# Sandwich block: moved weight loads, a split first tile, V copied by ScalarE, other banks for one transpose turn, a cut last tile

## The diff under test

1. Tile 0 of x is loaded in two halves of 1024 columns, and the statistics of a half wait for that half alone.
2. The order in which weight loads are released changes. Role A: both halves of V's weights after tile 0 of x (before: tiles 1 and 2), K's after tile 1 (before: 3), Q's after tile 2 (before: 4). Role B: both halves of V's after tile 2 (before: 1 and 2); K and Q as before.
3. In the prologue ScalarE copies V out of PSUM; before, VectorE did.
4. The part of the output projection for tile 1 that runs in attention takes its two banks in another order.
5. `h2_turn(0)`, in the middle of tile 2 of the output projection, transposes through banks 4 and 5; before through banks 0 and 1. The other turns keep their banks.
6. The last tile of the last pass is computed as two halves of 256 columns in two banks, and scaled and counted half by half.

```diff
--- before.py
+++ after.py
@@ -187,6 +187,7 @@
         self.plan_loads()
         self.bf = [[] for _ in range(8)]
         self.x_in, self.x_mv, self.x_cast, self.x_sq = {}, {}, {}, {}
+        self.x_part = {}
         self.h1_v, self.h1_s, self.h1_tr = {}, {}, {}
         self.p_tok, self.av_tok, self.avn_tr, self.gat_tok = {}, {}, {}, {}
         self.o_done = range(14)
@@ -394,13 +395,19 @@
         w = [self.x_cast[t - 4]] if t >= 4 else []
         if t == 4:
             w.append(self.x0_half)
-        self.x_in[t] = self.q.dma("Y", self.xin[t % 4][:, :],
-                                  self.d["x"][t], w)
+        n = 2 if t == 0 else 1
+        self.x_part[t] = [self.q.dma(
+            "Y", self.xin[t % 4][:, D // n * i:D // n * (i + 1)],
+            self.d["x"][t][:, D // n * i:D // n * (i + 1)], w)
+            for i in range(n)]
+        self.x_in[t] = self.x_part[t][-1]
 
     def x_stats(self, t):
 
         x, st, mv = self.xin[t % 4], self.k["st"][t % 2], self.k["mv"][t % 4]
-        ta = self.stats(st, [(x[:, 512 * j:512 * j + 512], [self.x_in[t]])
+        part = self.x_part[t]
+        ta = self.stats(st, [(x[:, 512 * j:512 * j + 512],
+                              [part[j * len(part) // 4]])
                              for j in range(4)], mv)
         self.x_sq[t] = self.spread(mv, [ta, self.c_tok])
 
@@ -510,8 +517,12 @@
         dst = self.V[g % 2][:, 2 * t0:2 * (t0 + n), 0:128]
         src = self.bank(b, 256 * n).rearrange("p (t c) -> p t c", c=128)
         free = self.tok.get(("V_done", g - 2))
-        ev = self.q.do("V", lambda e: e.tensor_copy(dst, src),
-                       [t, free, self.ones_tok])
+        if g > 0:
+            ev = self.q.do("V", lambda e: e.tensor_copy(dst, src),
+                           [t, free, self.ones_tok])
+        else:
+            ev = self.q.do("S", lambda e: e.copy(dst, src),
+                           [t, self.ones_tok])
         self.bf[b] = [ev]
         self.tok["v_mm", g] = t
         self.tok["proj_end"] = t
@@ -744,13 +755,16 @@
     def gen_o(self):
 
 
-        for kc in self.o_done:
-            for c in (2, 3):
-                self.mm(self.bank(4 + c)[:, :], self.gat[:, kc, 128:256],
-                        self.wo_at[kc][:, 512 * c:512 * c + 512],
-                        kc == 0, False, [self.ct("wo", kc), self.gat_tok[kc]]
-                        + (self.bf[4 + c] if kc == 0 else []))
-                yield 512
+        c0 = self.ring[self.ring_at % 2] - 4
+        c1 = 5 - c0
+        order = [(kc, c0) for kc in range(4)] + [(kc, c1) for kc in range(4)]
+        order += [(kc, c) for kc in self.o_done[4:] for c in (c0, c1)]
+        for kc, c in order:
+            self.mm(self.bank(4 + c)[:, :], self.gat[:, kc, 128:256],
+                    self.wo_at[kc][:, 512 * c:512 * c + 512],
+                    kc == 0, False, [self.ct("wo", kc), self.gat_tok[kc]]
+                    + (self.bf[4 + c] if kc == 0 else []))
+            yield 512
 
     def attention(self):
         us = self.units()
@@ -804,8 +818,9 @@
         self.ring, self.ring_at = [6, 7], 0
         ng = len(r.GROUPS)
         after = {}
-        for key, t in ((("v", 0, 0), 1), (("v", 0, 1), 2), (("k", 0), 3),
-                       (("q", 0), r.Q0 and 8 or 4), ("gate", r.Q0 and 9 or 5),
+        for key, t in ((("v", 0, 0), r.Q0 and 2), (("v", 0, 1), r.Q0 and 2),
+                       (("k", 0), r.Q0 and 3 or 1), (("q", 0), r.Q0 and 8 or 2),
+                       ("gate", r.Q0 and 9 or 5),
                        (("k", 1), r.NK - 2), (("q", 1), r.NK - 1),
                        (("v", 1, 0), r.NK - 1), (("v", 1, 1), r.NK - 1)):
             after.setdefault(t, []).append(key)
@@ -832,6 +847,7 @@
         work = chain()
         per = 128 * KC * (r.NK + r.NQ) // r.NK
         debt = 0
+        weights(0)
         self.x_stats(0)
         self.x_norm(0)
         self.scale(0)
@@ -907,7 +923,7 @@
             done = {}
             for n, (kc, c) in enumerate(order):
                 if t == 2 and n == 2 * KC:
-                    self.h2_turn(0)
+                    self.h2_turn(0, 4)
                 if t == 0 and c == 0:
                     self.cast_to("wo", kc)
                     if kc % 3 == 2 and self.small:
@@ -926,7 +942,7 @@
             if t in (1, 2):
                 self.cast_to(("wg", "wu")[t - 1], 0)
             if t > 1:
-                self.h2_turn(t - 1)
+                self.h2_turn(t - 1, 4 * ((t - 1) % 2))
             self.o_norm(t, sb, done)
 
     def o_norm(self, t, sb, done):
@@ -964,11 +980,10 @@
         if t + 2 < r.NQ:
             self.load_xb(t + 2, [self.spill[t], th])
 
-    def h2_turn(self, t):
+    def h2_turn(self, t, sb):
 
         q = self.q
         h2 = self.h2b[t % 2]
-        sb = 4 * (t % 2)
         for half in range(2):
             b = sb + half
             for k in range(8):
@@ -1055,7 +1070,7 @@
         for n, (i, g) in enumerate(early):
             ready = self.ffn_mm(i, g)
             if n == turn_at:
-                self.h2_turn(r.NQ - 1)
+                self.h2_turn(r.NQ - 1, 0)
             self.ffn_act(i, g, ready)
         self.tok["o_rest"] = [self.h2_tr[r.NQ - 1], *self.spill.values()]
         self.ring, self.ring_at = [0, 1, 2, 3, 4, 5, 6, 7], 2 * ni
@@ -1155,13 +1170,18 @@
         q, r = self.q, self.r
         self.f_free, self.out = {}, {}
         for t in range(r.NQ):
-            b = (bank0 + t) % 8
-            for i in range(ITN):
-                m = DC * WDS + i // 2
-                w = [self.ct("wd", m)] + (self.bf[b] if i == 0 else [])
-                tk = self.mm(self.bank(b)[:, :], self.hdn[:, t, i, :],
-                             self.wd[m % WES][:, 512 * (i % 2):][:, 0:512],
-                             i == 0, i == ITN - 1, w, tok=(i == ITN - 1))
+            cut = 512 if t < r.NQ - 1 else 256
+            tks = []
+            for h in range(512 // cut):
+                b = (bank0 + t + h) % 8
+                for i in range(ITN):
+                    m = DC * WDS + i // 2
+                    w = [self.ct("wd", m)] + (self.bf[b] if i == 0 else [])
+                    tk = self.mm(self.bank(b)[:, 0:cut], self.hdn[:, t, i, :],
+                                 self.wd[m % WES][:, 512 * (i % 2) + cut * h:]
+                                 [:, 0:cut],
+                                 i == 0, i == ITN - 1, w, tok=(i == ITN - 1))
+                tks.append((b, tk))
             if t < r.NQ - 1:
                 self.load_y(t, [tk])
             if t > 0:
@@ -1169,14 +1189,18 @@
             if t == 1:
                 self.load_y(r.NQ - 1, self.out[0])
             f, mv, st = self.f[t % 2], self.k["mv"][t % 4], self.k["std"]
-            ev = q.do("V", (lambda f=f, b=b: lambda e: e.tensor_tensor(
-                f[:, :], self.bank(b)[:, :], self.k["ds2"][:, :], ALU.mult))(),
-                [tk, self.ds_tok[DC], self.ds_tok[DC + 1],
-                 self.f_free.get(t - 2)])
-            self.bf[b] = [ev]
-            for j in range(2):
-                tb = q.do("V", (lambda t=t, j=j, f=f: lambda e: e.bn_stats(
-                    st[:, t, DC + j, :], f[:, 256 * j:256 * j + 256]))(), [ev])
+            for h, (b, tk) in enumerate(tks):
+                c = slice(cut * h, cut * h + cut)
+                ev = q.do("V", (lambda f=f, b=b, c=c, cut=cut: lambda e: e.tensor_tensor(
+                    f[:, c], self.bank(b, cut), self.k["ds2"][:, c],
+                    ALU.mult))(),
+                    [tk, self.ds_tok[DC], self.ds_tok[DC + 1],
+                     self.f_free.get(t - 2)])
+                self.bf[b] = [ev]
+                for j in range(h, h + cut // 256):
+                    tb = q.do("V", (lambda t=t, j=j, f=f: lambda e: e.bn_stats(
+                        st[:, t, DC + j, :], f[:, 256 * j:256 * j + 256]))(),
+                        [ev])
             ta = q.do("V", (lambda t=t, mv=mv: lambda e: e.bn_aggr(
                 mv[:, 0:2], st[:, t, :, :].rearrange("p a b -> p (a b)")))(),
                 [tb])
```

## The program it belongs to

```python
def attn(x, q_w, k_w, v_w, o_w, gate_w, gate_b):   # 16 heads of 128
    q, k, v = proj(q_w), proj(k_w), proj(v_w)      # x @ w.T, split in heads
    scores = where(causal, q @ k.T / sqrt(128), -1e30)
    av = softmax(scores) @ v
    out = av * sigmoid(q @ gate_w.T + gate_b)
    return out @ o_w.T
def ffn(x, gate_w, up_w, down_w, gate_s, up_s, down_s):
    hdn = silu((x @ gate_w.T) * gate_s) * ((x @ up_w.T) * up_s)
    return (hdn @ down_w.T) * down_s
# x: (4, 2048, 2048) float32; inner width of the FFN 5632
x = x + layernorm(attn(layernorm(x)))
x = x + layernorm(ffn(layernorm(x)))
```

## Baseline

| | us |
|---|---|
| time, median of 3 (lowest to highest) | 1715.67 (1714.37 to 1716.13) |
| time of the profiled execution | 1717.66 |
| its span, slowest core (core 6, role A) | 1715.9 |
| spans of the role A cores 0, 2, 4, 6 | 1714.6, 1712.6, 1713.4, 1715.9 |
| spans of the role B cores 1, 3, 5, 7 | 1710.0, 1711.7, 1712.7, 1711.5 |
| TensorE matmul (PE) busy, core 6 | 1661.5 (97%) |
| VectorE (DVE) busy | 552.1 (32%) |
| ScalarE (ACT) busy | 369.2 (22%) |

### Its profile

How to read it: one execution, slowest core, us unless ns; L and a number is a source line. 1 busy time by engine, 2 the same in 40 slices (tenths; PEclk the granted TensorE clock), 3 DMA queues, 4 the chain that set the end, 5 groups by cost and what they waited for, 6 DMA issues and landing times.

```text
span 1715.9 us, 29179 instructions; the slowest of 8 cores (1710.0 to 1715.9 us)
## 1 busy us (share of the span) xinstructions
PE 1661.5 (97%) x11759; PEld 1108.6 (65%) x11820; DVE 552.1 (32%) x1222; ACT 369.2 (22%) x617; POOL 127.6 (7%) x245
## 2 busy tenths in 40 slices
PE   3999999999999899999999999999999999999996
PEld 3677677777765445666666666666666788888742
DVE  5555565555563565111111111111111011111254
ACT  3543434444343223111111111111111000000022
POOL 0000000000000000000000000000002111111000
PEclk9999999999999999999999999999999999999998
DMA  9634333433323336344334433443346454444476
GB/s 245 116 62 87 63 64 74 89 59 62 63 38 99 123 147 163 66 74 74 63 61 74 75 62 62 74 74 62 62 74 119 85 71 71 72 72 71 78 222 196
DMA packets 44348, 153.14 MB, mean 89 GB/s; under 512 B 5168, under 2 KB 6320, under 8 KB 39600
## 3 DMA queue, kind: packets, MB, share of 16 engines
q0 software_dynamic: 34704, 102.81, 35.5%
q1 hardware_dynamic: 9504, 48.38, 8.6%
HBM read 235.09 MB, written 18.87 MB: 148 GB/s over the span
## 4 chain that ended last, share of the span: by engine, by line
PE 93%; DMA 3%; DVE 2%; issue 1%; ACT 0%; DVEq 0%; ACTq 0%; SPq 0%; POOLq 0%
PE psum L358 92%; PE psum L363 1%; DMA xin<-x_l 1%; DMA a_wb<-wq_d 1%; DVE st L388 1%; DMA a_yb<-y_d 0%; DVE a_xb L944 0%; DVE a_Bb L550 0%; DVE a_V L513 0%; DVE a_yb L1205 0%; DVE psum L631 0%; ACT a_yb L1199 0%; ACT a_absq L533 0%; DVE a_yb L1210 0%; ACT a_h1b L418 0%
## 5 line engine op out<-in xcount | busy, mean ns | idle before, releaser
L358 PE MATMUL psum<-a_h2T,a_fw 128*128 128x384 bf16 x4128 | 671.3, 326 | 0.0
L358 PEld LDWEIGHTS psum<-a_h2T,a_fw 128*128 128x128 bf16 x4128 | 403.9, 98 | 266.8
L358 PE MATMUL psum<-a_wd,a_hdn 128*128 128x256 bf16 (+1 forms) x2764 | 344.6, 288 | 0.4
L358 PEld LDWEIGHTS psum<-a_wd,a_hdn 128*128 128x128 bf16 x2772 | 271.2, 98 | 73.5
L358 PE MATMUL psum<-a_h1T,a_wb 128*128 128x384 bf16 x1536 | 292.2, 326 | 2.5 <-DMA a_wb<-wq_d 0.6
L1035 DVE SCALAR_TENSOR_TENSOR a_hdn<-psum,cf,a_sg 128x384 bf16<-128x384 f32 x132 | 81.5, 618 | 594.4 <-PE psum L358 589.6
L1026 ACT ACTIVATE a_sg<-psum,cf 128x384 bf16<-128x384 f32 x132 | 76.5, 580 | 592.5 <-PE psum L358 592.5
L358 PEld LDWEIGHTS psum<-a_h1T,a_wb 128*128 128x128 bf16 x1536 | 145.4, 98 | 85.0 <-issue 0.9
L638 ACT ACTIVATE a_P<-psum 128x512 bf16<-128x512 f32 x192 | 109.5, 570 | 236.4 <-DVE psum L631 230.8
L358 PE MATMUL psum<-a_wb,a_h1T 128*128 128x256 bf16 x1152 | 148.9, 275 | 5.5 <-DMA a_wb<-wv_d 5.5
L631 DVE TENSOR_TENSOR psum<-psum,a_Bb 128x128 f32<-128x128 f32 (+3 forms) x225 | 108.0, 480 | 59.8 <-PE psum L358 59.7
(11 more groups left out here) (84 smaller groups left out, 852.3 us busy)
## 6 DMA issues: line engine op xcount, KB each, us to landing
a_fw<-wg_d POOLq DMA_DIRECT2D x43, 512.0 KB, 5.2
a_fw<-wu_d POOLq DMA_DIRECT2D x43, 512.0 KB, 6.0
a_wd<-wd_d POOLq DMA_DIRECT2D x66, 256.0 KB, 4.1
xin<-x_l SPq DMA_DIRECT2D x9, 1024.0 KB, 13.0
a_xb<-x_l SPq DMA_DIRECT2D x9, 1024.0 KB, 5.0
y_d<-a_xb SPq DMA_DIRECT2D x9, 1024.0 KB, 3.9
a_yb<-y_d SPq DMA_DIRECT2D x9, 1024.0 KB, 7.1
a_wb<-wv_d POOLq DMA_DIRECT2D x16, 512.0 KB, 7.9
```

Source lines behind the costliest of these rows:

```text
L358: return self.q.do("T", lambda e: e.matmul(out, lhsT, rhs, start=start, stop=stop, skip_group_check=True), waits, tok)
```

## Expected

The prediction took TensorE (97% busy) as the bound, so gains come only where it stands still. Role A's 6.5 + 2.5 + 0.5 = 9.5 us gave 1706.2 us, role B's 7 us gave 1705.7; forecast 1706.2, range 1702.5 to 1710.5.

## Measured

Run time stayed within half a per cent, down by 0.33%.

The changed kernel takes 1709.62 us (median of eight executions, lowest 1709.07) where the kernel before took 1715.61 us beside it: ratio 0.9967, 95% interval 0.9957 to 0.9977, so 6.0 us or 0.33% faster. The predicted time was 1706.2 us, with a range from 1702.5 to 1710.5.

A forecast was written before the change was run, and what follows sets the result against it.

The forecast's parts named there:

- bank term: Transpose turn in the output projection, every core: 4.5 us wait and 2.9 us slow matmuls removed, 0.9 us wait added; net 6.5 us.
- slow stretch: About 13 matmuls after the wait for VectorE's copy, running slower than the quick 213 ns each: 2.9 us to be regained.
- wait for V's weights: Start of role A: first V matmul waits 5.45 us; earlier release, sharing DMA engines with x, was to gain half, 2.5 us.
- split of tile 0 of x: Start of role A: splitting tile 0 alone gives little, because tile 1's arrival comes next.
- cut last tile: Kernel's tail: takes half of the 0.68 us scaling and one statistics piece off, 0.5 us.
- Role B, predicted 7.0 us shorter: Whole role B span: 7 us off 1712.7 us in the longest core, giving 1705.7 us.
- Role A's sum: Whole role A: 6.5 + 2.5 + 0.5 = 9.5 us gained, giving about 1706.2 us.
- V's copy moved to ScalarE: Role B's prologue: ScalarE's copies unload VectorE, whose statistics TensorE awaits; with later V weights (minus 0 to 2 us), together nothing.

## Review

### Why the prediction was right in direction and range, and 3.5 us too large in size

**The main cause.** The kernel became 6.0 us faster, and 5.5 us of it came because the transposes of the first normed tile no longer go through the banks that TensorE's next matmuls need. Before, TensorE stood still for 4.54 us in the middle of the output projection, until VectorE had copied the transposes out of those banks, and ran at half its clock behind the wait. With that change alone the kernel took 1710.85 us against 1716.31 us, 5.5 us less; with all other changes and without that one it took 1715.79 us, within the noise of the same 1716.31 us. The 0.5 us between 5.5 and 6.0 can't be told from noise either. The bank change acts on all eight cores.

**The bank term, predicted at 6.5 us on every core, was right in mechanism and a little too large.** It was the sum of a wait of 4.5 us removed, a stretch at the lower clock removed (2.9 us) and a new wait of 0.9 us. The old wait is gone on every core, and the new one measured 0.93 us. The stretch between the first and the last scaling of the second layer norm fell by 5.9 us on role A (120.1 to 114.2) and by 5.6 us on role B (90.4 to 84.8). The mis-sized part is the slow stretch: its 2.9 us were read from one core. On core 1 of role B the 14 matmuls behind the wait took 4.7 us, where 3.0 us is the quick rate, and the stretch shrank by 5.3 us; so the term was 1.7 us there (5.3 - 4.5 + 0.9). In the mean it was 2.3 us on role A and 2.0 us on role B by the same sum, and 2.7 us on core 6, from which the term was read.

**Half of the 5.5 us wait for V's weights, 2.5 us, was counted as a gain of role A's start; it did not come.** The wait did fall, from 5.4 to 5.9 us on the role A cores to 0 to 2.1 us, but attention began only 0.5 us earlier (77.0 to 76.5), and with the old order of loads put back at 77.5. Over the traces of all kernels it began at 77.0 us with early weights and at 77.1 us with late ones. What the row of a wait says is not what its removal gives. From 14 us to the start of attention TensorE's wait for V's weights fell from 5.6 to 1.0 us in the mean of the four cores, and its waits for the scaled tiles of x (for ScalarE) rose from 4.9 to 8.8 us: the tiles of x came later in turn. A tile of x took 15.1 to 16.5 us from issue to landing (medians of the four cores, without tile 0), where it had taken 12.9 to 13.6 us. Role A's DMA engines are full in either kernel. Core 6 before:

```profile
10.00:26.00 16.00, 4.77 (x43) 4.32 (x44) 11.92 (x31) 8.32 (x9) 1.72 (x3) 1.00 1.01 282
26.00:60.00 34.00, 27.82 (x238) 21.27 (x237) 21.66 (x49) 21.73 (x22) 3.17 (x6) 1.00 0.98 209
```

and after:

```profile
10.00:26.00 16.00, 5.06 (x45) 4.61 (x46) 11.72 (x28) 8.02 (x8) 1.75 (x4) 1.00 1.02 263
26.00:60.00 34.00, 28.07 (x249) 20.95 (x247) 20.32 (x47) 23.35 (x29) 2.64 (x5) 1.00 1.00 225
```

The last three numbers are the granted clock, the share of the DMA engines and GB/s; the share is 0.98 to 1.02 throughout, and TensorE's busy time in these 50 us is 32.6 us before and 33.1 us after. The statistics of tile 3 of x, the first to show it, begin 1.3 us later (23.58 us instead of 22.28), and those of tile 4 by 4.6 us. In the changed kernel VectorE waited for tile 4:

```profile
31.26 2.48 DVE L389 BATCH_NORM_STATS2 st<-xin 128x6 f32<-128x512 f32 x4 [3.26 <-DMA xin<-x_l]
```

where it began at 26.69 us before. That the DMA engines set this stretch is read from the traces; no run changed the bytes. Nor did a run undo the split of tile 0 of x, to which the prediction gave little.

**The cut last tile, 0.5 us, gave nothing.** The term took the scaling and the statistics of the first half to be hidden behind the second half's matmuls. VectorE was still finishing the tile before, whose residual rows had come late, so nothing was hidden: with the tile whole again the time was 1709.88 us against 1709.58, the same within the noise, and on core 6 the stretch from the scaling to the aggregate took 1.64 us where it takes 1.90 us with the cut.

**Role B, predicted 7.0 us shorter, became 5.1 us shorter and now sets the end; that, and a span taken for a time, is what lies between forecast and result.** The mean role B core went from 1711.8 to 1706.7 us (uncertain by about 0.7 us). For role B the sum gave 1705.7 us, 3.9 us under the measured 1709.6. Of the 1.9 us that its gain was short of 7.0, 0.9 us are the bank term (5.6 us, not 6.5), 0.5 us the cut tile, and 1.2 us a later start of attention, for which the sum had nothing; attention itself, without a term too, gave back 0.8 us. That the later start comes from the later V weights is not shown: with the bank change alone, whose loads are those of before, attention on role B began later still, at 110.7 us. All other changes without the bank change made the mean role B core 1.3 us longer than before, so together they gave role B nothing. Another 1.7 us are a slip: the 1705.7 us are a span and were taken as a time, while the time is 1.6 to 1.8 us above the longest span. With 5.1 us and that offset role B's longest core of the trace, 1712.7, gives 1712.7 - 5.1 + 1.7 = 1709.3 us, within 0.3 us of what came.

**Role A's sum was near by luck.** Its mean core went from 1713.1 to 1704.5 us, 8.6 us where 9.5 were predicted. But of the 8.9 us between the means of the two traces only 5.9 (bank change) and 0.5 (start, within the scatter) belong to terms of the sum; 0.9 us in attention and 1.6 us at the end had none. As role B now ends 2.2 us later in the mean, about 2 us of role A's gain buy nothing.

**V's copy moved to ScalarE was predicted to unload VectorE and to be worth nothing net; the sum was right, one reason for it wasn't.** With the copy back on VectorE the kernel took 1709.6 us in the mean, and role B's attention began at 110.1 us instead of 109.7. Role B's prologue did not get quicker from it: its tiles follow each other in 4.4 us before and after. What fills them is a loop through TensorE's transposes, ScalarE's copy of their second half and ScalarE's scaling of the next tile, here on core 1 before:

```profile
60.98 1.06 PE L363 MATMUL psum<-cb,b_h1b 128*128 128x128 bf16 x16
...
62.13 1.01 ACT L446 COPY b_h1T<-psum 128x1024 bf16<-128x1024 bf16 x1 [1.16 <-PE psum L363]
...
63.04 2.10 ACT L418 ACTIVATE b_h1b<-xin,mv 128x2048 bf16<-128x2048 f32 x1
...
65.39 1.05 PE L363 MATMUL psum<-cb,b_h1b 128*128 128x128 bf16 x16 [0.31 <-DVE mv L390]
```

From one tile's transposes to the next are 4.41 us, of which the three steps fill 4.17. So the waits that the profile put down to VectorE's statistics ended, by this reading, with that loop; no run shortened one of its steps.

**Parts without a term.** The prediction gave none to the changed order of banks in the part of the output projection that runs in attention. Before, TensorE waited 0.7 to 0.9 us there on role A and 1.1 us on role B for ScalarE's copy of Q; after, 0 and 0.3 us, and attention is 0.9 and 0.8 us shorter in the mean. This is read from the traces; no run changed that part alone. With the copy of V back on VectorE role A's attention was 455.8 us instead of 455.0 although that wait was gone: TensorE waited 0.7 us longer instead (2.0 us in seven waits, not 1.3) for a cast to bf16 by VectorE that attention needs (`a_Bb`). Role A's end became 1.6 us shorter, and not by the cut: between the start of VectorE's last scaling and the end of the span lie 8.1 us on the role A cores before and with the bank change alone, 6.6 us in the changed kernel and 6.6 us with everything but the cut. What shortened this stretch, in which the last output is still written to DRAM, is left open.

### What to carry to other kernels

When two streams of work share TensorE, give the transposes the banks whose reader finishes first, not those that the next matmuls need: here a copy at the end of VectorE's queue, behind a whole layer norm, otherwise held TensorE for 4.54 us, in which it ran nothing; count the slow clock that followed the wait as well. When a wait for a load is to be shortened while the DMA engines are full, ask which other load pays for it before a gain is put in the sum. And where two kinds of cores end within a few microseconds, sum each kind by itself, add what lies between the longest span and the time, and take the maximum; what one of them gains beyond the other is lost.

### What the runs showed that was not expected

- A wait of 4.5 us cost 1.7 to 2.8 us more at the clock of 1.2 GHz behind it (granted clock 0.50 in the 6 us after it on core 6), and how much differed from core to core: the same stretch took 119.5 to 120.6 us on the four role A cores before, and 114.2 to 114.3 us on all four after. Without the wait the scatter is gone too.
- The start of attention differs by up to 3.7 us between the role A cores of one trace and by up to 5.1 us between its role B cores (107.5 to 112.4 us in the changed kernel), and the last stretch, from the first down-projection matmul on, by up to 2.7 us. That scatter puts the slowest core 1.3 us above the mean of the longer role, and it hides a change of 1 us at the start or at the end. The stretches between hardly scatter: attention took the same on all cores of a role to within 0.2 us.
- The releaser that the profile names for a wait can be a bystander: for the same wait of 1.7 us it named V's copy where ScalarE did it and the scaling where VectorE did.
